# Batch 0's patches in a product of their own, and the other patches among the attention chunks

## The edit

Two more inputs hold batch 0's patches ready for one product of 24 matmuls with 36 rows, and their features as rows for the squares. From them and batch 0's text the whole `x0T` is made, then all keys and values for 164 positions, before the nine patch groups. These are cut into parts of six products: one ahead of the keys, three among the first states, the other 32 behind the outputs of the first nine turns, with two banks in place of four. Squares, patch normalisation and the first layernorm go into the same turns. Text chunks 3 to 9 come first, then 2, 0, 1 (the patches) and 10; the states of chunks 0 to 2 are made ahead. Rows of chunks 0, 1 and 2 go to banks 7, 5 and 6, and chunk 0's scores stand ahead of the states. The weight splitting has a table of turns, from the fifth turn on, and expert weights load as the pixels' memory comes free.

```diff
-PATCH_BANK = (0, 1, 5, 6)
-PROJ_BANK = (4, 7, 2, 3)
-LN_GROUPS = (range(9, 17), range(17, 25), range(25, 33), range(33, 41), EARLY, LATE)
-NORMED = tuple(t for g in LN_GROUPS for t in g)
+PATCH_BANK = (2, 3)
+PROJ_BANK = (4, 6, 5, 7)
+IMAGES = 3
+ORDER = (3, 4, 5, 6, 7, 8, 9, 2, 0, 1, 10)
+LN_GROUPS = (range(12, 20), range(20, 28), range(28, 36), range(36, 41), range(8, 12), range(0, 8))
+STATS_TURN = (None, None, 3, 7, 10, 11)
+PART = 6
+PARTS_OF_PATCH = 24 // PART
+READ_TURN = (0, 2, 3, 4, 5, 6, 7, 8, 9)
+PARTS_IN_TURN = (3, 4, 3, 4, 3, 4, 3, 4, 4)
+EXPERTS = (0, 1, 6, 7, 2, 3, 4, 5)
+UNIT_TURN = (4, 4, 5, 7, 7, 8, 10, 10, 11, 11, 12, 12, 13, 13, 13, 14, 14, 14, 15, 15, 15, 16, 16, 16, 17, 18, 19, 21)
+NORMED = tuple(t for c in ORDER for t in range(4 * c, min(4 * c + 4, TILES)))
...
+        def nst_of(c):
+            return nsti[c - 1] if c < IMAGES else nst[c % 2]
+        def crow_of(c):
+            return crowi[c] if c < IMAGES else crow[c % 2]
+        def rows_bank(c):
+            return bank[5] if c == 1 else bank[6] if c == 2 else bank[7]
...
+            sp.dma_start(img0[:], pixels0).then_inc(s_img0, 16)
+            sp.dma_start(feat0[:], features0).then_inc(s_feat0, 16)
+            sp.dma_start(hres3[:, 12:20, :], text[:, 12 - PTILES:20 - PTILES]).then_inc(s_txt[0], 16)
+            sp.dma_start(aw[:], attn_w).then_inc(s_attw, 16)
...
+            def turn(t):
+                if t:
+                    add_norm(turn_norms(t))
+                if t < PTILES:
+                    squares(t)
+                if 0 < t <= PTILES:
+                    std_patch(t - 1)
+                if t in STATS_TURN:
+                    std_text(STATS_TURN.index(t))
+                for n in turn_units(t):
+                    high(n)
             act.wait_ge(s_kgr, 1)
             rows(0)
             rows(1)
-            for c in range(CHUNKS):
-                if c + 1 < CHUNKS:
-                    xT_out(c + 1, 0)
-                for n in turn_units(2 * c):
-                    high(n)
-                if c + 1 < CHUNKS and nt(c + 1) > 2:
-                    xT_out(c + 1, 1)
-                if c > 1:
-                    norm2(c - 1)
-                if c + 1 < CHUNKS:
+            state_out(1)
+            rows(2)
+            state_out(2)
+            rows(3)
+            state_out(3)
+            rows(4)
+            std_text(1)
+            add_norm(turn_norms(0))
...
+                if i + 1 < CHUNKS:
+                    xT_out(i + 1, 0)
+                turn(2 * i)
+                if i + 1 < CHUNKS and nt(i + 1) > 2:
+                    xT_out(i + 1, 1)
+                if i > 1:
+                    norm2(i - 1)
+                if IMAGES <= c < CHUNKS - 1:
                     state_out(c + 1)
-                for n in turn_units(2 * c + 1):
-                    high(n)
-                if c + 2 < CHUNKS:
+                turn(2 * i + 1)
+                if IMAGES <= c < CHUNKS - 2:
                     rows(c + 2)
-                if c:
-                    add_norm2(c - 1)
-                std2(c)
-                if c == 0:
+                if i:
+                    add_norm2(i - 1)
+                std2(i)
+                if i == 0:
                     norm2(0)
...
+            part_n = itertools.count()
+            def patches(n):
+                for _ in range(n):
+                    p, part = divmod(next(part_n), PARTS_OF_PATCH)
+                    i, j = p // 3, p % 3
+                    if part == 0:
+                        pe.wait_ge(s_img[min(j, 1) if i == 0 else i + 1], 16)
+                        if p >= 2:
+                            pe.wait_ge(s_patout, p - 1)
+                    for k in range(PART * part, PART * part + PART):
+                        dr, s, c = k // 6, k // 3 % 2, k % 3
+                        ins = pe.matmul(bank[PATCH_BANK[p % 2]][:, 0:193], imgT[:, 2 * i + dr, j + s, c, :], wcT[:, k, :],
+                                        start=(k == 0), stop=(k == 23))
+                    if part == PARTS_OF_PATCH - 1:
+                        ins.then_inc(s_pat, 1)
...
+            pe.wait_ge(s_img0, 16)
+            for k in range(24):
+                ins = pe.matmul(bank[0][0:NPATCH, 0:193], img0[:, k, :], wcT[:, k, :], start=(k == 0), stop=(k == 23))
+            ins.then_inc(s_pat0, 1)
...
+            turn(0, 0)
+            patches(1)
+            turn(0, 1)
+            pe.wait_ge(s_x0n, 2)
+            for m in range(2):
+                pe.transpose(bank[5][0:DH, P * m:P * m + P], x0n[:, DH * m:DH * m + DH], ident[:])
+            for m in range(2):
+                ins = pe.transpose(bank[5][0:DH, 2 * P + NPATCH * m:2 * P + NPATCH * m + NPATCH], h0n[:, DH * m:DH * m + DH],
+                                   ident[0:NPATCH, 0:NPATCH])
+            ins.then_inc(s_x0t, 1)
+            pe.wait_ge(s_attw, 16)
+            pe.wait_ge(s_x0T, 1)
+            for half in range(2):
+                for which in range(2):
+                    for k in range(2):
+                        hp = 2 * half + k
+                        for m in range(2):
+                            ins = pe.matmul(bank[PROJ_BANK[2 * which + half]][:, SPAD * k:SPAD * k + SPAD],
+                                            (wkT, wvT)[which][:, m, P * hp:P * hp + P], x0T[:, m, :],
+                                            start=(m == 0), stop=(m == 1))
+                    ins.then_inc(s_k0, 1)
+            for m in range(2):
+                ins = pe.matmul(bank[0][:, 0:SPAD], wgR[:, m, :], x0T[:, m, :], start=(m == 0), stop=(m == 1))
+            ins.then_inc(s_g8, 1)
...
+            pe.wait_ge(s_kvout, NH)
             scores(0)
-            rows(1)
+            pe.wait_ge(s_vvout, NH)
+            for c in range(IMAGES):
+                rows(c)
+            patches(1)
             pe.wait_ge(s_st0, 1)
-            for c in range(CHUNKS):
-                if c + 1 < CHUNKS:
-                    turn(c + 1, 0)
+            pe.wait_ge(s_rows, 2)
+            state(0)
+            rows(3)
+            patches(1)
+            pe.wait_ge(s_rows, 4)
+            state(1)
+            patches(1)
+            pe.wait_ge(s_rows, 6)
+            state(2)
+            rows(4)
+            for i in range(CHUNKS):
+                c = ORDER[i]
+                if i + 1 < CHUNKS:
+                    turn(i + 1, 0)
                 pe.wait_ge(s_ns, c + 1)
                 pe.wait_ge(s_rows, 2 * c + 2)
-                if c:
-                    pe.wait_ge(s_z, c)
-                if c >= 2:
-                    pe.wait_ge(s_pos, c - 1)
-                past(c, 0)
-                if c:
-                    ranks(c - 1)
-                pe.wait_ge(s_sm, c + 1)
-                last = present(c, 0)
-                if nt(c) > 2:
-                    past(c, 1)
-                    last = present(c, 1)
+                if i:
+                    pe.wait_ge(s_z, i)
+                if i >= 2:
+                    pe.wait_ge(s_pos, i - 1)
+                past(i, 0)
+                if i:
+                    ranks(i - 1)
+                pe.wait_ge(s_sm, i + 1)
+                last = present(i, 0)
+                if nt(i) > 2:
+                    past(i, 1)
+                    last = present(i, 1)
                 last.then_inc(s_o, 1)
-                if c + 1 < CHUNKS and nt(c + 1) > 2:
-                    turn(c + 1, 1)
-                if nt(c) > 2:
-                    if c:
-                        pe.wait_ge(s_pos, c)
-                    past(c, 2)
-                    present(c, 2)
-                    past(c, 3)
-                    present(c, 3).then_inc(s_o, 1)
-                if c + 1 < CHUNKS:
+                if 2 * i < len(PARTS_IN_TURN):
+                    patches(PARTS_IN_TURN[2 * i])
+                if i + 1 < CHUNKS and nt(i + 1) > 2:
+                    turn(i + 1, 1)
+                if nt(i) > 2:
+                    if i:
+                        pe.wait_ge(s_pos, i)
+                    past(i, 2)
+                    present(i, 2)
+                    past(i, 3)
+                    present(i, 3).then_inc(s_o, 1)
+                if 2 * i + 1 < len(PARTS_IN_TURN):
+                    patches(PARTS_IN_TURN[2 * i + 1])
+                if IMAGES <= c < CHUNKS - 1:
                     state(c)
-                if c + 2 < CHUNKS:
+                if IMAGES <= c < CHUNKS - 2:
                     rows(c + 2)
-                if c + 1 < CHUNKS:
-                    scores(c + 1)
+                if i + 1 < CHUNKS:
+                    scores(i + 1)
...
+            def patch_read(p):
+                acc, t = bank[PATCH_BANK[p % 2]], tmp[p % 2]
+                v.wait_ge(s_pat, p + 1)
+                st.link(v.tensor_scalar(sd2[:, 32 + p:33 + p], acc[:, D:D + 1], -1.0 / PFEAT, None, ALU.mult))
+                v.scalar_tensor_tensor(out=t[:], in0=sumwb, scalar=sd2[:, 32 + p:33 + p], in1=acc[:, 0:D],
```

(239 more changed lines are left out.)

530 lines of the change are left out of this document (200 added, 330 removed).

## What the kernel has to compute

```python
h = tok(x)                                # patches: layernorm, then @ W.T + b      [32, 36, 192]
h = concatenate([h, txt], axis=1)         #                                         [32, 164, 192]
x = layernorm(h)
k0, v0, g0 = (x @ w_key.T)[0], (x @ w_value.T)[0], sigmoid(x @ w_gate.T)[0]         # of batch 0 alone
q = x @ w_query.T                         # of every batch
for t in range(164):                      # 8 heads, state fw 64 x 64
    retrieved[:, t] = q[:, t] @ fw
    fw = 0.95 * fw + 0.1 * g0[t] * outer(k0[t], v0[t])
h = h + x + retrieved @ w_out.T
x = layernorm(h)
xf = rms_norm(x) * norm_w                 # top 2 of 8 experts for each token
h = h + x + sum(prob[e] * (silu(xf @ gate[e].T) * (xf @ up[e].T)) @ down[e].T for e in top2)
```

## The kernel as it stood

| | before |
|---|---|
| median of 3 runs | 623.17 us (619.19 to 624.02) |
| profiled execution | 619.29 us, span 617.5 us |
| busy, share of the span: PE | 500.2 us, 81% |
| DVE (VectorE) | 363.3 us, 59% |
| ACT (ScalarE) | 296.8 us, 48% |
| POOL (GpSimd) | 186.8 us, 30% |
| mean granted TensorE clock | 0.894 |

### One profiled run, no edit

The page is one execution under the profiler, slowest core; times in us unless marked ns, Lnnn a source line. Parts: engine busy times, 40 slices in busy tenths (PEclk is TensorE's granted clock), DMA queues, the critical chain, the costliest instruction groups (busy, mean ns, idle before and its releaser), DMA issues. The chain is left out here.

```text
span 617.5 us, 12751 instructions
## 1 busy us (share of the span) xinstructions
PE 500.2 (81%) x3132; PEld 468.7 (76%) x3133; DVE 363.3 (59%) x1235; ACT 296.8 (48%) x744; POOL 186.8 (30%) x270
## 2 busy tenths in 40 slices
PE   5999999987875778710899999999999999999300
PEld 2799998876754557500899999999999999999300
DVE  2658854365755555665456566666656565655286
ACT  0368854336555455452344444444444444444262
POOL 0000000005573545654033333333333333333300
PEclk9999998697895987755899999999999999999755
DMA  8982205411232122312222222222222222222299
GB/s 355 436 362 102 103 1 185 182 31 53 78 91 64 64 74 84 96 60 98 59 70 73 75 75 75 75 75 75 75 75 71 73 67 75 72 75 67 93 421 303
DMA packets 52027, 71.62 MB, mean 116 GB/s; under 512 B 18993, under 2 KB 45426, under 8 KB 50466
## 3 DMA queue, kind: packets, MB, share of 16 engines
q1 hardware_dynamic: 39632, 47.93, 24.1%
q0 software_dynamic: 8208, 16.95, 7.7%
q10 hardware_dynamic: 4162, 6.45, 2.8%
HBM read 49.43 MB, written 21.86 MB: 115 GB/s over the span
## 5 line engine op out<-in xcount | busy, mean ns | idle before, releaser
L688 POOL DMA_INDIRECT disp<-xf,posu x82 | 81.8, 998 | 202.5 <-ACT xf L579 177.2
L700 POOL DMA_INDIRECT ydram<-ysb,dnow x89 | 87.3, 981 | 69.4 <-POOL dnow L697 66.4
L1361 DVE TENSOR_TENSOR hh<-sg,bank 128x384 f32<-128x384 f32 x89 | 49.3, 554 | 93.5 <-ACT sg L641 93.5
L641 ACT ACTIVATE sg<-bank 128x384 f32<-128x384 f32 x89 | 43.7, 491 | 114.0 <-PE bank L966 114.0
L962 PE MATMUL bank<-wa,xh 128*128 x178 | 67.5, 379 | 0.0
L964 PE MATMUL bank<-wa,xl 128*128 x178 | 60.3, 339 | 0.0
L966 PE MATMUL bank<-wa,xl 128*128 x178 | 60.3, 339 | 0.0
L963 PE MATMUL bank<-wa,xh 128*128 x178 | 60.2, 338 | 0.0
L965 PE MATMUL bank<-wa,xh 128*128 x178 | 59.8, 336 | 0.0
L868 PE MATMUL pair<-nst,xT 96*128 96x208 f32 x164 | 45.4, 409 | 13.5 <-DVE posu L1264 7.8
L697 POOL COPY dnow<-dest 128x1 uint32 (+1 forms) x89 | 16.4, 184 | 121.8 <-DVE ysb L1371 121.8
(11 more groups left out here) (234 smaller groups left out, 1173.5 us busy)
## 6 DMA issues: line engine op xcount, KB each, us to landing
xs<-disp SPq DMA_DIRECT2D x89, 96.0 KB, 2.0
imgT<-in_pixels SPq DMA_DIRECT2D x4, 1536.0 KB, 17.7
band<-in_bands SPq DMA_DIRECT2D x4, 1536.0 KB, 12.9
yall<-ydram ACTq DMA_DIRECT2D x5, 768.0 KB, 12.9
hres<-in_text SPq DMA_DIRECT2D x1, 3072.0 KB, 33.7
wa<-in_gate_up_w SPq DMA_DIRECT2D x8, 384.0 KB, 8.6
ring<-in_gate_up_w SPq DMA_DIRECT2D x32, 96.0 KB
yall<-ydram SPq DMA_DIRECT2D x4, 768.0 KB, 13.8
```

The source lines that it names most:

```text
L688: pool.indirect_dma_start(disp, bass.IndirectOffsetOnAxis(ap=posu[c % XBUF][:, 2 * j + k:2 * j + k + 1], axis=0), xfd[c % XBUF][:, j, :], None
L700: pool.indirect_dma_start(ydram, bass.IndirectOffsetOnAxis(ap=dnow[b][:], axis=0), ysb[b][:], None).then_inc(s_ys[b], 16)
L1361: v.tensor_tensor(hh[o][:], sg[o][:], bank[2 * o + 1][:, 0:DE], ALU.mult).then_inc(s_hh, 1)
```

## Forecast, written ahead of the run

TensorE was taken to fill the preparation, an engine-to-engine chain to bound the chunks. 78 + 4 x 22 + 17 + 5 x 14.5 = 255.5 us to the last chunk's start, 12.5 us less, 16 with clock: 607 us (588 to 622).

## On the chip

Change in run time: +0.94%.

The change made the kernel slower: 628.46 us (median of 10 runs, 625.19 to 635.05) beside 622.5 us before (10 runs, 619.19 to 624.02), a ratio of 1.0094 with a 95% interval of 1.0066 to 1.0122. The profiled execution of the change took 631.64 us (span 629.8 us), one of its longer ones, and that of the kernel before 619.29 us, one of its shorter ones; so the two spans differ by 12.3 us where the medians differ by 6.

What follows compares the result with a forecast made beforehand.

Steps and rivals of the forecast that it cites:

- First outputs near 78 us, 49 us earlier: Preparation ahead of the chunks: with batch 0's patches computed alone, first outputs come near 78 us, some 49 us earlier.
- Four chunks of 22 us and one of 17 us, because TensorE would be nearly full (105 us): First five chunks: with patch parts moved in, PE is nearly full, so four take 22 us each, the fifth 17 us.
- a chain from engine to engine sets the period: Chunk loop before the change: no engine is full, waits between engines set the 14.1 us between masks.
- Squares, norms and patch adds move along, with no time of their own in the sum: First chunks: 27.1 us of squares, about 14 us of norms, 14.8 us of patch adds move in, without a separate term.
- 14.5 us a chunk afterwards: Chunks behind the five with patch parts: five terms of 14.5 us, since weight splitting left out early is crowded there.
- A few us more from the clock held up by the patches: Chunk loop: clock held up by patches, and tiles already normalised, raise the gain from 12.5 to 16 us.
- The way to a slower kernel: in-order queues put each patch part and square in front of a residual: Chunk loop: 26 us for four chunks, 20 for the fifth, 17 after; kernel 642 us; slower by over 1% 0.11.
- Nothing behind the last chunk's start: From the last chunk's start to the end: no term, so its 12.5 us earlier start carries through.

## Afterwards

### Why the prediction was wrong

The prediction said 607 us (588 to 622), faster by over 1% with a chance of 0.74. Measured were 628.46 us against 622.5 us, slower by 0.94%, which is the outcome within 1% that got 0.15.

**Main cause of the outcome.** The change moved work out of a preparation that TensorE filled into a loop of chunks, hoping for the loop's idle time. On balance none of it went there. The first score mask came 61.5 us earlier, and the five intervals from mask to mask that hold the patch products took 65.8 us longer (68.3 to 134.1 us); TensorE's busy time in them rose by 65.1 us, and its idle time stayed (18.8 us before, 19.5 us after). The idle time stayed because each chunk's patch products stand in TensorE's queue ahead of what the other engines wait for (the state and the next scores stand behind four patch parts in a row, 8 us), while the products need banks that VectorE frees late in its own in-order queue. Two kernels with the same work in another order show it. With VectorE's reads of finished patches moved ahead, the five intervals took 123.0 us and the kernel 616.17 us beside 619.48 us before (ratio 0.9878, 0.9825 to 0.9932). With the 8 us of patch parts behind the next scores, they took 114.5 us, TensorE's idle time fell to 8.3 us, and the kernel took 608.6 us beside 619.48 us (ratio 0.986, 0.978 to 0.994). The change itself, run again, stood at 1.011 (1.0062 to 1.0159). This accounts for the gain that did not come. That the kernel ended slower, and not level, is also due to the stretch behind the last mask: of the 12.3 us between the two traces 4.3 us were there at the last mask, and 5.8 us came before the experts began.

**Step by step:**

- *First outputs near 78 us, 49 us earlier.* Too cautious. The first mask came at 63.8 us, and the first product of its outputs began at 64.58 us. Had the rest gone as forecast, this would have made the kernel some 13 us faster than predicted.
- *Four chunks of 22 us and one of 17 us, because TensorE would be nearly full (105 us).* This is the step that failed. The five took 23.6, 36.2, 25.7, 26.1 and 22.5 us, 134.1 us together. The work itself was sized well: patches 14 us a chunk at the full clock, and the chunk's own products (114.6 - 71.6) / 5 = 8.6 us beside the 8 us estimated. What was missing is 19.5 us of idle time, of which the sum held 1 us, and 7.6 us of patch products at the low clock (71.6 us where 32 parts of 2 us make 64); the 0.6 us a chunk add 3 us. The sum took TensorE as the only queue, though the prediction itself had said that a chain from engine to engine sets the period.
- *Squares, norms and patch adds move along, with no time of their own in the sum.* They do cost time. With the squares cut to a few columns the five intervals fell to 122.6 us. With five of six patch products left out and early reads of finished patches they still took 93.2 us, not the 68.3 us of the kernel before. Read as a ladder of single executions: 68.3 us before, 93.2 us with the moved work of ScalarE and VectorE and few products, 123.0 us with all products, 132 to 134 us with the reads where the change has them.
- *14.5 us a chunk afterwards.* Right on the mean: 73.0 us for five (20.2, 14.3, 14.6, 13.6 and 10.4), the same as before, though VectorE is busy 57.7 us in them where it was 43.5.
- *A few us more from the clock held up by the patches.* No gain is seen. The granted clock was 0.94 in the five intervals with patches (0.88 before), but 0.73 in the five behind them (0.80 before), and the patch products themselves ran partly at the low clock. In the stretches where TensorE had to stop, the clock fell:

```profile
89.90:92.10 2.20, 2.13 (x12) 1.84 (x12) 1.00 0.00 0
95.00:100.90 5.90, 5.85 (x24) 5.57 (x24) 0.71 0.22 73
103.20:107.40 4.20, 4.10 (x24) 3.83 (x24) 1.00 0.91 340
113.30:117.00 3.70, 3.65 (x11) 3.68 (x12) 0.50 0.00 0
117.00:120.40 3.40, 3.40 (x14) 3.13 (x13) 0.66 0.00 0
```

These are the patch products of the longest interval (window, length, PE, weight load, granted clock, DMA). After a stop of 6.02 us the granted clock was 0.50, its level of 1.2 GHz, and 24 records took 7.08 us that took 4.10 us at 1.00. The Trainium skill, "TensorE: Matmul & The Clock Gate", Part 1, says that the array runs throttled by default and that activity releases it; this trace agrees, 0.50 behind the stop and 1.00 in the stretch before it.

- *The way to a slower kernel: in-order queues put each patch part and square in front of a residual.* This mechanism came, and the prediction gave slower by over 1% a chance of 0.11 only. It priced four chunks at 26 us, the fifth at 20 us and the later ones at 17 us. The first two were near what came (27.9 us on the mean, 22.5 us). The later chunks took 14.6 us on the mean and the first outputs came 13 us earlier than the 78 us it started from, so the kernel ended 6 us slower and not 20.
- *Nothing behind the last chunk's start.* The sum carried its gain unchanged to the end. From the last mask to the experts the change took 34.0 us where the kernel before took 28.2 us.

**What stays open.** From the last mask to TensorE's first instruction of the expert stage it took 28.2 us before, 34.0 and 31.5 us in two traces of the change, and 26.4 us with four patch parts behind the scores. What grew is VectorE's run of small instructions from the last residual to the table of slots, 6.3 us before (first two lines) and 16.5 us in the change (last two), while what stands around it became 4.4 us shorter:

```profile
272.61 0.41 DVE L1206 SCALAR_TENSOR_TENSOR hres<-pair,lt,hres 128x192 f32<-128x192 f32 x1
278.92 0.92 DVE L1321 TENSOR_TENSOR tabf<-cst,ct 128x728 f32<-128x728 f32 x1
...
275.01 0.42 DVE L1243 SCALAR_TENSOR_TENSOR hres<-pair,lt,hres 128x192 f32<-128x192 f32 x1
291.48 0.92 DVE L1361 TENSOR_TENSOR tabf<-cst,ct 128x728 f32<-128x728 f32 x1
```

It took 10.8 us in the second trace of the change, 18.0 us with the early reads and 7.0 us with four patch parts behind the scores. No run tested why. How the loss in the five intervals divides between late reads, the place of the patch parts and the squares on ScalarE is not settled either, since each cure also shortens the others' waits and no two were tried together with all products in place. More accumulators were not tried: all eight banks are in use. The Trainium skill, "PSUM — Partial Sum Buffer", section "PSUM bank collisions raise a hardware error", says that semaphores must guard PSUM by bank and quadrant and not by address. By that rule two patches in the two column halves of one bank would not free TensorE from VectorE's read; no run here shows it.

### What to carry to other kernels

Idle time in a loop that passes from engine to engine is not by itself room for work of another stage. Here 64 us of products put into it lengthened it by 65.8 us, and by 46.2 us once the longer half stood behind what the other engines wait for. Before such a move, write down for each engine's queue what stands behind the inserted piece and who waits for it, and put the piece behind the last thing that releases another engine (here the next scores: 114.5 us in place of 134.1 us). A read that frees a buffer belongs as early in the reader's queue as its data allow, however short it is: reads of 0.4 us each in the wrong place cost 9 to 11 us in five chunks (132.0 and 134.1 us in two executions, 123.0 us in one with the reads moved).

### What was not expected of the hardware

Taking away most of TensorE's products made it wait longer for the same reads (10.3 to 20.7 us), so that 45.5 us less busy time bought 33 us. TensorE's other work then ran at a lower granted clock, 0.78 in the intervals with few products and 0.94 with all of them, and took longer: the scores of the same chunks were busy 13.4 us where they had been 9.8 us.
